# Re-ordered loads and spread weight splits in the prologue of a state-space and mixture-of-experts kernel, with the first group's projections on two pairs of banks

## The edit

The first group's loads and projections are taken out of the loops (they start at group 1 for those steps) and written out ahead of them. The sync queue loads the first group's tokens first, then the modulation columns that the first normalisation needs, then the feature columns of `W_in`, the rest of `W_in`, the rest of the modulation, `W_out` and the experts; small vectors are issued from ScalarE's queue. VectorE normalises the first group before any split, and splits `W_in` in two parts. ScalarE makes the high parts of the experts and of `W_out`, GpSimd the low parts of the experts, VectorE the low part of `W_out`. The gate rows move on TensorE behind `ft2`, the second half of the modulation behind `ft3`. In the first group the feature tiles and the `z` tiles alternate between the banks `pa` and `pe_`, and a tile waits for the tile before last. Buffers of the staged weights change with it, so that they don't lie in tiles which the first group writes.

```diff
...
-        POOL0 = Steps("pool_0", ["z_ident", "ident", "o_tri", "tri", "neghalf", "eps", "zero", "s0", "s1",
-                                 "yeps", "bz"])
-        ACT0 = Steps("act_0", ["silu_c", "expa", "g0"])
-        PE0 = Steps("pe_0", ["grow", "mod", "g0"])
-        DVE0 = Steps("dve_0", ["sgn", "abs", "max", "grow"] + [f"m{j}{k}" for j in range(4) for k in range(KT)]
-                     + ["a_rep", "whi", "wlo"] + [f"wo{k}{x}" for k in range(XT) for x in ("hi", "lo")]
-                     + [f"e{k}{x}" for k in range(KT) for x in ("hi", "lo")] + ["ghi", "glo", "wg0", "tmask", "is_lo", "bhi", "blo", "bsel", "bmix"] + [f"eb{t}" for t in range(T)])
+        POOL0 = Steps("pool_0", ["z_ident", "ident", "neghalf", "eps", "zero", "o_tri", "tri", "s0", "s1", "yeps", "bz"]
+                      + [f"elo{i}" for i in range(4)])
+        ACT0 = Steps("act_0", ["silu_c"] + [f"ehi{i}" for i in range(4)] + [f"wohi{k}" for k in range(XT)] + ["g0", "expa"])
+        PE0 = Steps("pe_0", ["mod01", "grow", "mod23", "g0"])
+        DVE0 = Steps("dve_0", [f"m{j}{k}" for j in range(2) for k in range(KT)] + ["fhi", "flo", "zhi", "zlo"]
+                     + [f"m{j}{k}" for j in range(2, 4) for k in range(KT)] + ["sgn", "abs", "max", "grow"]
+                     + ["ghi", "glo", "wg0", "tmask", "is_lo", "bhi", "blo", "bsel", "bmix"] + [f"eb{t}" for t in range(T)]
+                     + [f"wolo{k}" for k in range(XT)] + ["a_rep"])
 
         lm_flat = lm[:, 0].rearrange("p h n -> p (h n)")
         gsgn, gabs = (lm_flat[0:NB, i * 2 * DM:(i + 1) * 2 * DM] for i in range(2))
-        feat_flat = feat[:].rearrange("p a f n -> p (a f n)")
-        stage_w = feat_flat[:, 0:KT * WC].rearrange("p (k n) -> p k n", k=KT)
-        stage_m = feat_flat[:, KT * WC:KT * (WC + 6 * DM)].rearrange("p (k n) -> p k n", k=KT)
-        stage_e = [gz[:, 0:4].rearrange("p a n -> p (a n)"), x2[:, 0:8].rearrange("p a n -> p (a n)")]
+        stage_w = feat[:, 1].rearrange("p f n -> p (f n)")[:, 0:KT * WC].rearrange("p (k n) -> p k n", k=KT)
+        stage_m = [gz[:, 3 * k:3 * (k + 1)].rearrange("p a n -> p (a n)") for k in range(KT)]
+        stage_e = [ex[:].rearrange("p a e n -> p (a e n)"), x2[:, 0:8].rearrange("p a n -> p (a n)")]
...
+        def proj_bank(x, i):
+
+            return pe_ if x.g == 0 and i % 2 else pa
...
+        loads = {s_c: [], s_feat: [], s_z: [], s_mod: [], s_wo: [], s_exp: []}
         wv = w_in.rearrange("(k p) n -> p k n", p=P)
         for k in range(KT):
-            loads[s_small].append((cT[:, k], c_in[:, k * P:(k + 1) * P].rearrange("b p -> p b")))
-        loads[s_small].append((stage_m, w_mod.rearrange("(k p) n -> p k n", p=P)))
-        for dst, src in ((gb_rep, gate_b), (a_rep, a_log), (dtb_rep, dt_bias), (d_rep, d_skip)):
-            loads[s_small].append((dst[:], src.rearrange("(o n) -> o n", o=1).to_broadcast([P, src.shape[0]])))
-        loads[s_small] += [(cw[:], conv_w.rearrange("(f p) k -> p f k", p=P)),
-                           (cb[:], conv_b.rearrange("(f p) -> p f", p=P)),
-                           (nw[:], norm_w.rearrange("(f p) -> p f", p=P))]
-        loads[s_proj] += [(stage_w[:, :, 0:ZH], wv[:, :, 0:ZH]),
-                          (stage_w[:, :, ZH:ZD], wv[:, :, DI + CD:]),
-                          (stage_w[:, :, ZD:WC], wv[:, :, ZH:DI + CD]),
-                          (stage_wo, w_out.rearrange("(k p) n -> p k n", p=P))]
+            loads[s_c].append((stage_m[k][:, 0:2 * DM], w_mod[k * P:(k + 1) * P, 0:2 * DM]))
+            loads[s_mod].append((stage_m[k][:, 2 * DM:6 * DM], w_mod[k * P:(k + 1) * P, 2 * DM:6 * DM]))
+        loads[s_feat].append((stage_w[:, :, CX:WC], wv[:, :, DI:DI + CD]))
+        loads[s_z] += [(stage_w[:, :, 0:ZH], wv[:, :, 0:ZH]),
+                       (stage_w[:, :, ZH:ZD], wv[:, :, DI + CD:]),
+                       (stage_w[:, :, ZD:CX], wv[:, :, ZH:DI])]
+        loads[s_wo].append((stage_wo, w_out.rearrange("(k p) n -> p k n", p=P)))
...
+        cond = [(cT[:, k], c_in[:, k * P:(k + 1) * P].rearrange("b p -> p b")) for k in range(KT)]
+        vectors = [(cw[:], conv_w.rearrange("(f p) k -> p f k", p=P)), (cb[:], conv_b.rearrange("(f p) -> p f", p=P))]
+        for dst, src in ((dtb_rep, dt_bias), (a_rep, a_log), (d_rep, d_skip), (gb_rep, gate_b)):
+            vectors.append((dst[:], src.rearrange("(o n) -> o n", o=1).to_broadcast([P, src.shape[0]])))
+        vectors.append((nw[:], norm_w.rearrange("(f p) -> p f", p=P)))
...
+            sp.dma_start(xin[:], x_of(0)).then_inc(s_xin, 16)
...
+            do(n_ve, pool, 0)
+            do(n_rstd, pool, 0)
+            do(n_lo, pool, 0)
+            do(halo, pool, 0)
+            do(n_lo, pool, 2)
+            for k in range(KT):
+                for i in range(2):
+                    cols = slice(i * EC // 2, (i + 1) * EC // 2)
+                    pool.wait_ge(ACT0.sem, ACT0.at[f"ehi{2 * k + i}"])
+                    pool.tensor_tensor(e_lo[:, k, cols], stage_e[k][:, cols], e_hi[:, k, cols].bitcast(F32),
+                                       ALU.subtract).then_inc(POOL0.sem, 1)
+            pool.wait_ge(s_vec, 16 * len(vectors))
+            pool.wait_ge(ACT0.sem, ACT0.at["g0"])
...
-                do(halo, pool, n)
+                do(halo, pool, n, T)
...
+            for dst, src in cond:
+                with nc.allow_non_contiguous_dma(reason="small vectors, once"):
+                    act.dma_start(dst, src).then_inc(s_c, 16)
+            for dst, src in vectors:
+                with nc.allow_non_contiguous_dma(reason="small vectors, once"):
+                    act.dma_start(dst, src).then_inc(s_vec, 16)
+            loaded(act, s_c)
             act.activation(scT[:], cT[:], ACT.Silu).then_inc(ACT0.sem, 1)
-            nc.scalar.preload_act_table_set("natural_log_exp_and_others")
-            act.activation(expa[:], a_rep[:], ACT.Exp).then_inc(ACT0.sem, 1)
-            act.wait_ge(PE0.sem, PE0.at["g0"])
-            act.activation(gates[:, 0].rearrange("p a n -> p (a n)"), pe_[:, 0], ACT.Copy).then_inc(ACT0.sem, 1)
-            table = ["natural_log_exp_and_others"]
+            act.wait_ge(DVE0.sem, DVE0.at["m11"])
+            act.wait_ge(s_vec, 16 * len(vectors))
...
+            def e_first(act, i):
+                loaded(act, s_exp)
+                cols = slice(i % 2 * EC // 2, (i % 2 + 1) * EC // 2)
+                act.activation(e_hi[:, i // 2, cols], stage_e[i // 2][:, cols], ACT.Copy).then_inc(ACT0.sem, 1)
+
+            do(n_h, act, 0)
+            do(n_h, act, 2)
+            do(ca0, act, 0)
+            do(ca1, act, 0)
+            do(ca2, act, 0)
+            do(si0, act, 0)
+            do(ca3, act, 0)
+            do(ca4, act, 0)
+            do(si1, act, 0)
+            do(ca5, act, 0)
+            e_first(act, 0)
+            do(si2, act, 0)
+            e_first(act, 1)
+            do(gzs, act, 0)
+            e_first(act, 2)
+            do(gzs, act, 1)
+            e_first(act, 3)
+            do(gzs, act, 2)
+            loaded(act, s_wo)
+            for k in range(XT):
+                act.activation(wo_hi[:, k], stage_wo[:, k], ACT.Copy, scale=nw[:, k:k + 1]).then_inc(ACT0.sem, 1)
+            do(gzs, act, 3)
+            act.wait_ge(PE0.sem, PE0.at["g0"])
+            act.activation(gates[:, 0].rearrange("p a n -> p (a n)"), py[:, 0], ACT.Copy).then_inc(ACT0.sem, 1)
...
-            loaded(dve, s_small)
-            dve.wait_ge(PE0.sem, PE0.at["grow"])
...
+            def split_w(dve, s_part, cols):
+                loaded(dve, s_part)
+                dve.tensor_copy(w_hi[:, :, cols], stage_w[:, :, cols]).then_inc(DVE0.sem, 1)
+                dve.wait_ge(DVE0.sem, DVE0.at["fhi" if s_part is s_feat else "zhi"])
+                dve.tensor_tensor(w_lo[:, :, cols], stage_w[:, :, cols], w_hi[:, :, cols].bitcast(F32), ALU.subtract).then_inc(DVE0.sem, 1)
+
+            def modulation(dve, js):
+                for j in js:
+                    for k in range(KT):
+                        c0 = (j * KT + k) * NB
+                        dve.tensor_scalar(modT[:, :, j, k], pd[:, 0, c0:c0 + NB], float(j % 2), None, ALU.add).then_inc(DVE0.sem, 1)
+
+            for t in range(T):
+                do(n_st, dve, t)
+            for t in range(T):
+                do(n_ag, dve, t)
+            for t in range(T):
+                do(n_xn, dve, t)
+            dve.wait_ge(PE0.sem, PE0.at["mod01"])
+            modulation(dve, (0, 1))
+            do(n_hi, dve, 0)
+            split_w(dve, s_feat, slice(CX, WC))
+            do(n_hi, dve, 2)
+            split_w(dve, s_z, slice(0, CX))
+            dve.wait_ge(s_vec, 16 * len(vectors))
+            do(tA0, dve, 0)
+            do(tB0, dve, 0)
+            do(tC0, dve, 0)
...
+            do(tC5, dve, 0)
+            dve.wait_ge(PE0.sem, PE0.at["mod23"])
+            modulation(dve, (2, 3))
+            dve.tensor_scalar(gsgn, px[0:NB, 0], 0.0, 2.0, ALU.is_ge, ALU.mult).then_inc(DVE0.sem, 1)
```

(248 more changed lines are left out.)

130 lines of the change are left out of this document (49 added, 81 removed).

## The computation

```python
mod = (silu(c) @ wmod).reshape(8, 6, 1, 256)           # sa, ca, ga, sb, cb, gb
ga, gb = (sign(g) * max(|g|, 0.25) for g in (ga, gb))
h = layernorm(x) * (1 + ca) + sa
z, xBC, dt = split(h @ W_in)                           # 512, 768, 8 columns
xBC = silu(causal_conv(xBC, conv_w, 4 taps) + conv_b)
dt = softplus(dt + dt_bias); A = -exp(A_log)
y = state_space(x, dt, A, B, C) + x * D                # 8 heads of 64, state of 128
y = rmsnorm(y * silu(z)) * norm_w
x = x + ga * (y @ W_out)
h = layernorm(x) * (1 + cb) + sb
w = softmax(h @ gate_w + gate_b); w = normalise(w where w >= 0.1)
x = x + gb * sum_e w[e] * (h @ expert_w[e] + expert_b[e])   # 8 experts, dense
```

## Baseline

| quantity | value |
|---|---|
| median of 3 executions | 2335.11 us (2333.49 to 2335.15) |
| the profiled execution's own time | 2337.88 us |
| its span in the profile | 2336.0 us |
| TensorE matmul busy (PE) | 2211.5 us, 95% |
| TensorE weight load busy (PEld) | 1872.4 us, 80% |
| VectorE busy (DVE) | 1758.2 us, 75% |
| ScalarE busy (ACT) | 1728.4 us, 74% |
| GpSimd busy (POOL) | 1613.9 us, 69% |
| mean granted TensorE clock | 0.973 of full speed |

### Its profile

How to read it: one execution, slowest core, us unless ns; L and a number is a source line. 1 busy time by engine, 2 the same in 40 slices (tenths; PEclk the granted TensorE clock), 3 DMA queues, 4 the chain that set the end, 5 groups by cost and what they waited for, 6 DMA issues and landing times. The chain is left out here.

```text
span 2336.0 us, 46074 instructions
## 1 busy us (share of the span) xinstructions
PE 2211.5 (95%) x13784; PEld 1872.4 (80%) x13784; DVE 1758.2 (75%) x4008; ACT 1728.4 (74%) x4298; POOL 1613.9 (69%) x1807
## 2 busy tenths in 40 slices
PE   2589999999999999999999999999999999999997
PEld 1468888888888888888888888888888888888875
DVE  4377787777878777888777787877778787778763
ACT  1277778777787877788777787787777878777862
POOL 1144777777777777677777767777777777676776
PEclk6598999999999999999999999999999999999999
DMA  4010112111111111111111111111111112111110
GB/s 115 30 55 28 60 60 64 52 51 64 35 62 60 65 47 55 61 39 60 63 64 47 55 49 48 60 65 56 50 61 35 62 60 65 46 56 55 35 55 19
DMA packets 82884, 126.60 MB, mean 54 GB/s; under 512 B 12656, under 2 KB 65744, under 8 KB 82640
## 3 DMA queue, kind: packets, MB, share of 16 engines
q1 hardware_dynamic: 82640, 123.66, 16.5%
HBM read 106.32 MB, written 17.30 MB: 53 GB/s over the span
## 5 line engine op out<-in xcount | busy, mean ns | idle before, releaser
L861 DVE SCALAR_TENSOR_TENSOR feat<-pa,cw,feat 128x512 f32<-128x512 f32 x576 | 429.1, 745 | 112.0 <-ACT feat L554 103.1
L1153 PE MATMUL pe<-e_hi,h_hi 128*128 128x512 f32 x1024 | 426.9, 417 | 4.0 <-ACT eacc L684 2.3
L1153 PE MATMUL pe<-e_lo,h_hi 128*128 128x512 f32 x1024 | 407.3, 398 | 0.0
L1153 PE MATMUL pe<-e_hi,h_lo 128*128 128x512 f32 x1024 | 407.2, 398 | 0.0
L623 ACT ACTIVATE lm<-lm,lndt 128x128 f32<-128x128 f32 x1024 | 325.8, 394 | 1.1
L613 ACT ACTIVATE lm<-lm,e3in 128x128 f32<-128x128 f32 x1024 | 318.4, 391 | 0.0
L1153 PEld LDWEIGHTS py<-xt,lm 128*128 128x128 f32 x2048 | 242.9, 193 | 51.8 <-DVE lm L917 32.5
L1153 PE MATMUL pa<-h_hi,w_hi 128*128 128x260 f32 x768 | 253.5, 330 | 23.1 <-DVE feat L861 17.1
L1039 DVE SCALAR_TENSOR_TENSOR eacc<-pe,wg,eacc 128x256 f32<-128x256 f32 x512 | 245.2, 479 | 33.5 <-PE pe L1153 18.3
L1153 PE MATMUL py<-xt,lm 128*128 128x64 f32 x2048 | 250.3, 276 | 17.2 <-DVE lm L917 17.2
L554 ACT ACTIVATE feat<-pa,cb,cw 128x512 f32<-128x512 f32 x192 | 149.3, 778 | 155.4 <-PE pa L1153 152.9
(11 more groups left out here) (169 smaller groups left out, 6316.2 us busy)
## 6 DMA issues: line engine op xcount, KB each, us to landing
lm<-cs_rows SPq DMA_DIRECT2D x128, 512.0 KB, 4.1
xin<-_attn_hidden_states_dram SPq DMA_DIRECT2D x32, 512.0 KB, 5.7
xres<-_attn_hidden_states_dram SPq DMA_DIRECT2D x128, 128.0 KB, 3.4
out_dram<-x SPq DMA_DIRECT2D x128, 128.0 KB, 2.0
feat<-in_L_wmod_dram SPq DMA_DIRECT2D x1, 1536.0 KB, 6.8
feat<-in_L_attn_W_in_dram SPq DMA_DIRECT2D x1, 1024.0 KB, 6.5
gz<-in_L_ffn_expert_w_dram SPq DMA_DIRECT2D x1, 1024.0 KB, 9.4
x<-in_L_ffn_expert_w_dram SPq DMA_DIRECT2D x1, 1024.0 KB, 12.0
```

The lines of the kernel that those rows point to most:

```text
L861: dve.scalar_tensor_tensor(out=acc, in0=pa[:, :, 1 + j:1 + j + HT], scalar=cw[:, f, j:j + 1], in1=acc, op0=ALU.mult, op1=ALU.add).then_inc ...
L1153: return pe.matmul(o, lhsT=l, rhs=r, start=start, stop=stop, skip_group_check=True)
```

## Expected

Loop bound by TensorE; where the change acts, nothing bound by throughput. First projection near 20 us, feature tiles and modulation to 44, `z` tiles to 53, statistics to `nabs` near 57; 2335.1 - 44.5 is about 2290 us, between 2279 and 2302.

## Measured

Run time went down by 1.5%.

| quantity | before | after |
|---|---|---|
| median of 4 executions | 2334.3 us (2332.48 to 2335.15) | 2299.38 us (2299.06 to 2299.44) |
| span of the profiled execution | 2336.0 us | 2297.6 us |
| start of `nabs` of the first group | 101.50 us | 65.23 us |
| from there to the end of the span | 2234.5 us | 2232.4 us |

The ratio is 0.9851, with a 95% interval of 0.9834 to 0.9868. `nabs` is the first step behind the first group's projections: VectorE's first work on the finished `dt` values. It starts 36.3 us earlier, and what follows it takes as long as before within 2.1 us, so the start of the program holds the difference. The two profiled spans are 38.4 us apart and the medians 34.9, because the profiled execution of the kernel before (2337.88 us) was slower than its median.

The account below looks back on a forecast made before the run.

Parts of the forecast that it names:

- the end moves with `nabs`: Whole kernel: the end moves by as much as the start of `nabs`, priced 44.5 us earlier.
- `nabs` at 57 us: End of the first group's projections: `nabs` starts near 57 us instead of 101.50, 44.5 us earlier.
- The first projection near 20 us: Start of the program: with tokens first and the feature columns' split on the path, the first projection starts near 20 us.
- the landing of the tokens, 6 us: Start of the program: the first group's tokens, now loaded first, take an estimated 6 us to land.
- late vectors: Denser start: late small vectors named as one way to lose the whole gain and end slower, chance 0.01.
- 2.6, for the split of the feature columns: Ahead of the first projection: splitting 1536 of 2576 columns costs about 0.6 x (1.49 + 2.84) = 2.6 us.
- Six feature tiles and 3 us of modulation, 24 us: First group's projections: six feature tiles in about 21 us on two pairs, plus 3 us for gate rows and remaining modulation.
- The trip of 6.17 us through a pair: Feature tiles: one trip through the bank pair takes 56.20 - 50.03 = 6.17 us; two pairs halve that.
- 9 us for the `z` tiles and the moved work: After the feature tiles: `z` tiles sharing VectorE and ScalarE with moved splits and gate rows take about 9 us, to 53.
- GpSimd's splits as a duration in parallel: Beside the `z` tiles: GpSimd's expert low parts, four of 1024 columns at about twice 1.05 us, end about 53 us.
- 4 us for the second group's statistics: Just before `nabs`: the second group's statistics, formerly hidden, add some 4 us.
- a slower end, about 2342 us: Whole kernel: late small vectors, or expert splits holding first loop passes 45 us or more, lose the gain; chance 0.01.

## Afterwards

### Why the prediction was right, and where its terms were off

**The main cause.** The kernel became 34.9 us faster (2334.3 to 2299.38 us) because the point at which the first group's projections end, the start of `nabs`, came 36.3 us earlier (101.50 to 65.23 us). Behind that point every profiled kernel of this study took between 2231 and 2235 us. Two parts of the change do this, and each was run alone. Two pairs of banks without the new order: 2312.08 us against 2336.92 us of the kernel before on that chip, `nabs` 24.7 us earlier. The new order without the second pair: 2319.1 us against the same, `nabs` 16.7 us earlier. Together they bring 36.3 us and not the sum of 41.4.

**Why the two don't simply add.** The new order starts the first projection 22.9 us earlier (27.16 instead of 50.03 us), and the pairs alone shorten the way from there to `nabs` from 51.5 to 24.1 us. With the new order and one pair it is 58.1 us (26.71 to 84.76), so the second pair saves 27.4 us of the way in the old order and 20.0 in the new. In the changed kernel the way is 38.1 us, 14.0 longer than with the pairs alone. Six feature tiles take 20.0 us against 19.1. From VectorE's last convolution tap to the last `dtb` (its step on the last of the four `z` tiles) it takes 12.8 us against 5.0, because the gate and bias rows now stand there and GpSimd's splits hold them up: with those splits moved to VectorE that stretch took 7.2 us, so 5.6 of its 7.8 us more are hold-up. And 5.3 us against almost nothing lie between that and `nabs`: the low part of `W_out` (1.66 us) and the second group's normalisation, which with the pairs alone had begun between the taps, at 58.74 us.

**The predicted time.** The prediction gave 2290 us between 2279 and 2302; measured were 2299.38. Its mechanism, that the end moves with `nabs`, held. It put `nabs` at 57 us, 8.2 us too early. That the time still lies inside the range is in part luck: three terms were too short by 12.3 us together, and one was too long by 4.0. With that one put right alone the forecast would have been 2286 us and the miss 13 us, where the range reached 12 us beyond the forecast. The terms were off by these amounts:

- *The first projection near 20 us*: 27.16, 7.2 too early. This is the term that was mis-sized most. The sum took the landing of the tokens, 6 us, as the only wait ahead of the normalisation (the statistics did start at 5.24 us), and priced ahead of the first projection neither the modulation nor the small vectors; it named late vectors only as something that might lose the whole gain. The normalised tokens were ready near 9.8 us and the modulation only near 15.9. ScalarE issues nine transfers before its first activation, loads a table at 10.28 us and makes `scT`, the modulation's input, at 11.57; the modulation matmuls, 3.56 us, follow, and in TensorE's order the transposes of the tokens stand behind them. Then ScalarE waits for the vectors, which it needs only later. So the transposes started 10.1 us behind the statistics instead of 4.1 before, the first normalised tile 4.6 us behind the transposes instead of 1.1, and the first projection 7.25 us behind that tile instead of 5.87. These three add 10.9 us, where the sum had allowed 2.6, for the split of the feature columns. With that one wait moved behind the normalised tiles the first projection started at 22.78 us, against 26.71 in two variants that kept it, and the kernel took 2296.28 us.
- *Six feature tiles and 3 us of modulation, 24 us*: 20.0, 4.0 too long. With the pairs alone, and none of the moved matmuls between them, six tiles took 19.1 us where the sum had 21. The trip of 6.17 us through a pair was measured with matmuls of 260 columns 0.22 us apart, which is 1.2 GHz; in the changed kernel they were so only up to 30.5 us, and 0.12 us apart behind that. The gate rows took 1.89 us at that pace and the second half of the modulation 1.85; VectorE waited 1.13 and 0.92 us for the two feature tiles behind them, so at most about 2 of the 3 us were paid.
- *9 us for the `z` tiles and the moved work*: 12.8, 3.8 too short. Three VectorE steps without a PSUM operand (the gate rows `grow`, the mix of the bias rows, the four expert bias rows) took 2.78, 2.50 and 3.13 us while GpSimd split the experts; with the splits made by VectorE itself they took 0.68, 0.48 and 1.13, and the whole stretch 7.2. The prediction priced GpSimd's splits as a duration in parallel and not as a load on VectorE.
- *4 us for the second group's statistics*: 5.3, with the low part of `W_out` among them.

The two rows of the kernel before that the first term is compared with, from TensorE's and from ScalarE's timeline:

```profile
43.04 1.09 PE L1191 MATMUL pa<-ident,xin 128*128 128x128 f32 x4 [20.70 <-DVE xin L838]
...
44.16 1.02 ACT L535 ACTIVATE hf<-pa,modT 128x256 f32<-128x256 f32 x2 [21.20 <-PE pa L1191]
```

The prediction also named a slower end, about 2342 us if 45 us or more were lost behind the start. That price doesn't follow, as 2290 and 45 are 2335, and no such loss was seen.

**The hold-up between VectorE and GpSimd.** It goes both ways: a copy of 128x8 on GpSimd took 4.05 us beside VectorE's own splits, where the same copy took 0.33 us in the changed kernel. In the changed kernel VectorE's step `grow` starts at 49.44 us, just behind the start of a GpSimd split at 49.34, and ends at 52.22, just behind that split's end at 51.68. The convolution taps, which have one operand in PSUM, kept their 2.31 us at 44.91 us with a split running from 45.37. The Trainium skill, SBUF — State Buffer, in the section SBUF: two separate sides, says that VectorE and GpSimd share a pair of ports which one of them holds for a whole instruction; the trace agrees, with the 2.78 us of `grow` beside 0.68.

**What stays open.** How much of the pairs' gain is overlap and how much TensorE's faster pace. Before, TensorE waited 3.2 us behind each feature tile and its matmuls came 0.22 us apart, the lower of its two clocks (1.2 GHz), but for the first of the sixth tile (0.12 us). With the pairs alone the first two tiles followed each other without a wait, and from the third, at 58.88 us, the matmuls ran at the higher (2.4 GHz). The granted clock from 50 to 80 us was 0.59 before and 1.00 with the pairs alone. One trip through a single pair took 6.2 us at the lower pace and 4.93 at the higher; over six tiles that is about 7.6 us, an estimate from these two trips. But the granted clock and the pace don't go together here: with the pairs alone the first two tiles ran at the lower pace with 1.00 granted from 50 to 60 us, and with the new order and one pair the first three did with 0.99 granted from 20 to 50 us. No run changed the clock by itself. The 2.1 us less behind `nabs` lie within what these kernels show there and are given no cause.

### What to carry to other kernels

A start that runs alone is worth pricing by one point: find the first step behind which the rest takes the same time in every variant, and count how far it moves. Work moved off the front of a path must be followed to where it lands; here 14 of the 22.9 us that the earlier start had won came back, 5.6 of them as hold-up between two engines and the rest mostly as work that nothing hid any more. When a split or copy is spread to GpSimd, ask which VectorE instructions without a PSUM operand run beside it, and let an engine wait for each load only where it first needs it.

### What the runs showed of the hardware

Nine small transfers issued by ScalarE kept it until 10.28 us, 0.63 to 2.20 us for each of the vectors, before its first table load; on an engine that stands on the first path, issuing is work. The hold-up of VectorE by GpSimd came to 6.1 us in the 14 us in which GpSimd made four splits. In the feature weights' split it shows in small: `w_lo` took 2.70 us for 1536 columns beside GpSimd's `h_lo`, where the kernel before took 2.84 us for all 2576, and GpSimd's `h_lo` took 1.91 us there and 1.26 later. A copy of 128x8 on GpSimd behind it took 1.71 us, beside `w_lo` too, against 0.19 for the same copy in the kernel before. These steps lie on the way to the first projection.
